# Attention and top-2 experts on one core: table, gate and bias work moved into the attention stage, and a 128x1 memory set behind each dispatch DMA

## The diff under test

The bank of partial results that a query tile doesn't use is lent to one small piece of work per tile. The last rank, the tables, the rows of the tiles, the hidden biases, the gates, the bias products and the factors are put at chosen query tiles of the attention loop. The second biases are laid out so that one transpose and one product serve four token tiles at once, and the bias of v is a 17th row of that table, so v is copied by ScalarE without an addition. The logits are copied out by ScalarE before VectorE adds their bias. The memory set that GpSimd waits for behind each indirect DMA writes 128x1 in place of 128x512. The scaling of weights is spread a little differently: two more of the high parts, and one more of the low parts, are made before the experts. The diff, cut:

```diff
-        SQUARES = {0: (7,), 1: (8,), 2: (9,), 3: (10,), 4: (11,), 5: (12,), 6: (13,), 7: (14,), 8: (15,)}
-        SCALES = {1: (0,), 3: (1,), 6: (2,), 10: (3,)}
-        HIGH = {2: (0,), 3: (1,), 4: (2,), 5: (3,), 6: (4, 5), 7: (6, 7), 10: (8,), 11: (9,), 12: (10,)}
-        HIGH_LATE = {0: (11,), 2: (12,), 4: (13,), 6: (14,), 8: (15,)}
-        LOW = {3: (0,), 4: (1,), 5: (2,), 6: (3,), 7: (4, 5), 8: (6,), 9: (7,), 11: (8,), 12: (9,)}
-        LOW_LATE = {0: (10,), 1: (11,), 3: (12,), 5: (13,), 7: (14,), 9: (15,)}
+
+
+        SQUARES = {0: (6,), 1: (7,), 2: (8,), 3: (9,), 4: (10,), 5: (11,), 6: (12,), 7: (13,), 8: (14,), 9: (15,)}
+        SUMS = {1: 0, 3: 1, 6: 2, 10: 3}
+        HIGH = {2: (0,), 3: (1,), 4: (2,), 5: (3,), 6: (4,), 7: (5,), 8: (6,), 9: (7,), 10: (8, 9), 11: (10,), 12: (11,),
+                13: (12,)}
+        HIGH_LATE = {0: (13,), 2: (14,), 4: (15,)}
+        LOW = {3: (0,), 4: (1,), 5: (2,), 6: (3,), 7: (4,), 8: (5,), 9: (6,), 10: (7,), 11: (8,), 12: (9,), 13: (10,)}
+        LOW_LATE = {0: (11,), 1: (12,), 2: (13,), 4: (14,), 6: (15,)}
+        BIAS = {7: 0, 8: 1, 9: 2, 11: 3}
...
+            sp.wait_ge(dense_clear, 1)
+            for i in range(G):
+                a = DENSE * i
+                sp.dma_start(b2rows[a:a + E, i, :], b2).then_inc(b2_in, 16)
+                sp.dma_start(b2rows[a + E:a + E + 1, i, :], bv.rearrange("(a d) -> a d", a=1)).then_inc(b2_in, 16)
...
+            pool.memset(b2rows[:, :, :], 0.0)
+            pool.memset(dense[:, :, :], 0.0)
+            step(pool.memset(tick[:, :], 0.0))
+            pool.memset(dense[:, :, E:E + 1], 1.0).then_inc(dense_clear, 1)
...
-                    step(pool.memset(tick[:, :], 0.0))
+                    step(pool.memset(tick[:, 0:1], 0.0))
...
+            def lg_copy(g):
+                act.wait_ge(logits_done, g + 1)
+                nc.scalar.copy(raw_lg[:, G * g:G * g + G, :],
+                               pO[g % 2][:, 0:G * E].rearrange("p (t e) -> p t e", e=E)).then_inc(lg_copied, 1)
...
+            for g in range(NG):
+                act.wait_ge(proj_done, 2 * NG + g + 1)
+                nc.scalar.copy(v[:, G * g:G * g + G, :],
+                               pA(g).rearrange("p (t d) -> p t d", t=G)).then_inc(v_copied, 1)
...
+                    if t == 1:
+                        exponentials()
+                    if t == 5:
+                        denseT_copy()
...
-                dve.wait_ge(logits_done, g + 1)
-                dve.tensor_tensor(lg[:, here, :], pO[0][:, 0:G * E].rearrange("p (t e) -> p t e", e=E),
-                                  brb[:, None, :].broadcast_to([P, G, E]), ALU.add).then_inc(lg_done, 1)
-                dve.wait_ge(lg_done, g + 1)
+                dve.wait_ge(lg_copied, g + 1)
+                step(dve.tensor_tensor(lg[:, here, :], raw_lg[:, here, :], brb[:, None, :].broadcast_to([P, G, E]),
+                                       ALU.add))
...
             inverse_std(2)
             dve.wait_ge(router_in, 32)
             dve.wait_ge(consts, 1)
+            inverse_std(3)
             choose(0)
-            inverse_std(3)
             rank(0)
-            for g in range(1, NG):
+            for g in range(1, NG - 1):
                 choose(g)
                 rank(g)
-
-            dve.tensor_tensor(ex[:, :, :], lg[:, :, :], top[:, :, 0:1].broadcast_to([P, NT, E]), ALU.subtract)
-            dve.tensor_tensor(gap[:, :], top[:, :, 1], top[:, :, 0], ALU.subtract).then_inc(gap_done, 1)
-
-            total = pO[1][:, E:2 * E]
-
-            step(dve.tensor_scalar(tiles_of[:, 0, :], total, 1.0 / P, 0.5 - 1.0 / (2 * P), ALU.mult, ALU.add))
-            step(dve.tensor_scalar(tiles_of[:, 1, :], tiles_of[:, 0, :], 0.75, float(1 << 23), ALU.max, ALU.add))
-            step(dve.tensor_scalar(tiles_of[:, 0, :], tiles_of[:, 1, :], -float(1 << 23), None, ALU.add))
-            step(dve.tensor_tensor_scan(cum[:, :], ones[:, 0:E], tiles_of[:, 0, :], 0.0, ALU.mult, ALU.add))
-            dve.tensor_tensor(start[:, :], cum[:, :], tiles_of[:, 0, :], ALU.subtract)
-
-            dve.tensor_tensor(erow[:, 2 * TILE_COLS:2 * TILE_COLS + E], total, regions[:, 1, :], ALU.add)
-            dve.tensor_scalar(limit[:, :], total[:, E - 1:E], float((E - 1) * REGION), None, ALU.add)
-
-            def experts_of_tiles():
+            choose(NG - 1)
+
+            def tables():
+                dve.tensor_tensor(ex[:, :, :], lg[:, :, :], top[:, :, 0:1].broadcast_to([P, NT, E]), ALU.subtract)
+                dve.tensor_tensor(gap[:, :], top[:, :, 1], top[:, :, 0], ALU.subtract).then_inc(gap_done, 1)
+
+                dve.wait_ge(total_read, 1)
...
-            dve.wait_ge(consts, 2)
-            experts_of_tiles()
-
-            dve.wait_ge(bias_in, 16)
-            for g in range(NG):
-                dve.wait_ge(proj_done, 2 * NG + g + 1)
-                dve.tensor_tensor(v[:, G * g:G * g + G, :], pA(g).rearrange("p (t d) -> p t d", t=G),
-                                  bvb[:, None, :].broadcast_to([P, G, D]), ALU.add).then_inc(v_copied, 1)
-                if g == 2:
-                    rows_of_tiles()
...
+            def add_bias(t, g, bank):
+
+                dve.wait_ge(b2_done, g + 1)
+                here = slice(G * g, G * g + G)
+                dve.wait_ge(o_read, t)
+                dve.tensor_tensor(xin[:, here, :], bank[:, :].rearrange("p (t d) -> p t d", t=G), xin[:, here, :],
+                                  ALU.add).then_inc(b2_added, 1)
+                dve.wait_ge(b2_added, g + 1)
...
-                    for g in SCALES.get(t + 1, ()):
-                        scales(g, pO[(t + 1) % 2])
+                    if t == 0:
+                        rank(NG - 1)
+                        tables()
+                    if t == 2:
+                        rows_of_tiles()
+                    if t == 4:
+                        bias_table()
+                        gates()
+                    if t == 11:
+                        dve.wait_ge(scale_done, NW)
+                        factors()
+                    if t == 12:
+                        factor_tables()
+                    if t in SUMS:
+                        scales(SUMS[t], pO[(t + 1) % 2])
+                    if t in BIAS:
+                        add_bias(t, BIAS[t], pO[(t + 1) % 2])
...
             project_qk(0)
+            project_qk(1)
             pe.wait_ge(consts, 1)
             ranks(0)
-            project_qk(1)
             x_transposes(3)
             router(2)
             project_qk(2)
             project_qk(3)
+            router(3)
+            project_qk(4)
+            project_qk(5)
             ranks(1)
-            router(3)
-            for n in range(4, 2 * NG):
-                project_qk(n)
-                if n == 5:
-                    ranks(2)
-            for g in range(NG):
-                project_v(g)
-                if g == 0:
-                    ranks(NG - 1)
-                if g == 2:
-                    pe.wait_ge(consts, 2)
-                    pe.wait_ge(spread_done, 1)
-                    pe.matmul(pO[1][:, 0:2 * TILE_COLS], ones[:, :], spread[:, :, :].rearrange("p n t -> p (n t)"),
-                              start=True, stop=True).then_inc(erow_made, 1)
-                if g == 3:
-
-                    pe.wait_ge(b1_in, 16)
-                    pe.wait_ge(onehot_done, 1)
-                    for c in range(NCH):
-                        ins = pe.matmul(pO[0][:, c * TILE_COLS:(c + 1) * TILE_COLS], b1rows[0:E, c:HID:NCH],
-                                        onehot[0:E, :], start=True, stop=True)
-                    ins.then_inc(b1_made, 1)
+            project_qk(6)
+            project_qk(7)
+            project_v(0)
+            project_v(1)
+            ranks(2)
+            project_v(2)
+            project_v(3)
...
+            def dense_transposes(bank):
+                pe.wait_ge(gates_done, 1)
+                for g in range(NG):
+                    ins = pe.transpose(bank[:, g * P:(g + 1) * P],
+                                       dense[:, G * g:G * g + G, :].rearrange("p t e -> p (t e)"), ident[:, :])
+                ins.then_inc(denseT_done, 1)
+
+            def bias_products(g, bank):
+                pe.wait_ge(b2_in, 16 * 2 * G)
+                pe.matmul(bank[:, :], denseT[:, g * P:(g + 1) * P], b2rows[:, :, :].rearrange("p t d -> p (t d)"),
+                          start=True, stop=True).then_inc(b2_done, 1)
...
+            def carry(t, bank):
+                if t and (t in SUMS or t in BIAS or t in (2, 4, 5, 12)):
+                    pe.wait_ge(o_read, t)
+                if t == 0:
+                    ranks(NG - 1)
+                if t == 2:
+                    tile_rows(bank)
+                if t == 4:
+                    hidden_biases(bank)
+                if t == 5:
+                    dense_transposes(bank)
+                if t == 12:
+                    factor_rows(bank)
+                if t in SUMS:
```

(195 more changed lines are left out.)

## What the kernel has to compute

```python
# x: (2, 1024, 128); 16 experts, hidden width 512, two experts per token
xn = layernorm(x)
k = xn @ Wk.T + bk;  q = xn @ Wq.T + bq;  v = xn @ Wv.T + bv
attn = softmax(where(causal, q @ k.T * 128 ** -0.5, -inf)) @ v
logits = xn @ Wr + br
topv, topi = top_k(softmax(logits), 2)
gate = sum(one_hot(topi, 16) * topv[..., None], axis=-2)
y[e] = relu(xn @ W1[e] + b1[e]) @ W2[e] + b2[e]
out = x + attn + sum(gate[e] * y[e] for e in range(16))
```

## Where the time went without the edit

| | us |
|---|---|
| median of 3 runs | 202.74 |
| lowest and highest | 201.43, 204.66 |
| profiled execution, its own time | 202.12 |
| span of the profiled execution | 200.4 |

### Its profile

The page is one execution under the profiler, slowest core; times in us unless marked ns, Lnnn a source line. Parts: engine busy times, 40 slices in busy tenths (PEclk is TensorE's granted clock), DMA queues, the critical chain, the costliest instruction groups (busy, mean ns, idle before and its releaser), DMA issues.

```text
span 200.4 us, 4865 instructions
## 1 busy us (share of the span) xinstructions
PE 167.4 (84%) x1472; PEld 146.8 (73%) x1472; DVE 120.8 (60%) x469; ACT 110.1 (55%) x318; POOL 103.1 (51%) x146
## 2 busy tenths in 40 slices
PE   6797872869998997977999999999999899995500
PEld 6764452836778867766999999999999899864500
DVE  2878579565697976256576655544444544334595
ACT  2556294024898958313878666666766565626000
POOL 7436888888888870000155555554555554560000
PEclk9999699556999999965899999999999999999975
DMA  5799996253111013454352101001100001004933
GB/s 148 144 344 406 407 407 232 66 160 98 43 40 39 27 40 80 90 127 107 83 138 75 37 16 43 27 11 43 40 30 24 30 28 35 24 4 112 297 116 105
DMA packets 23529, 21.65 MB, mean 108 GB/s; under 512 B 3601, under 2 KB 18347, under 8 KB 23504
## 3 DMA queue, kind: packets, MB, share of 16 engines
q1 hardware_dynamic: 20976, 17.10, 28.1%
q0 software_dynamic: 2528, 4.24, 6.1%
HBM read 14.98 MB, written 7.32 MB: 111 GB/s over the span
## 4 chain that ended last, share of the span: by engine, by line
PE 68%; DVE 19%; issue 5%; ACT 3%; DMA 2%; another core or an unknown queue 1%; POOL 0%; DVEq 0%; ACTq 0%
PE pO L1060 20%; PE pS L909 7%; PE pO L944 7%; PE pS L1048 6%; PE pS L1050 5%; PE pS L1049 5%; DVE xin L779 5%; PE pT L924 4%; PE pO L984 3%; PE pT L1018 2%; ACT xT L509 2%; PE pS L837 2%; DMA xin<-in_L_attn_x 2%; DVE slots L551 1%
## 5 line engine op out<-in xcount | busy, mean ns | idle before, releaser
L396 POOL DMA_INDIRECT pairs_dram<-ybuf,pair x47 | 46.2, 984 | 60.2 <-DVE ybuf L756 49.1
L509 ACT ACTIVATE xT<-pS,b1t 128x128 f32<-128x128 f32 x188 | 53.5, 370 | 33.5 <-PE pS L1050 32.7
L1060 PE MATMUL pO<-w,xT 128*128 x376 | 52.3, 283 | 0.4 <-DVE ybuf L756 0.4
L1060 PEld LDWEIGHTS pO<-w,xT 128*128 128x128 f32 x376 | 46.0, 193 | 0.6 <-issue 0.6
L1048 PE MATMUL pS<-xT,w1hi 128*128 128x128 f16 x188 | 35.5, 225 | 2.0 <-DVE xT L749 1.0
L388 POOL DMA_INDIRECT slots_dram<-rows,slotrow x32 | 31.9, 997 | 10.0 <-POOL tick L390 8.6
L1049 PE MATMUL pS<-xT,w1hi 128*128 128x128 f16 x188 | 35.5, 225 | 0.0
L1050 PE MATMUL pS<-xT,w 128*128 128x128 f16 x188 | 35.5, 225 | 0.0
L748 DVE CAST xT<-pT 128x128 f16<-128x128 f32 x47 | 13.7, 291 | 36.0 <-PE pT L1018 34.1
L1048 PEld LDWEIGHTS pS<-xT,w1hi 128*128 x188 | 21.7, 115 | 3.0 <-issue 1.6
L1049 PEld LDWEIGHTS pS<-xT,w1hi 128*128 x188 | 21.8, 116 | 0.1
(11 more groups left out here) (143 smaller groups left out, 246.6 us busy)
## 6 DMA issues: line engine op xcount, KB each, us to landing
w<-in_L_ffn_W SPq DMA_DIRECT2D x8, 1024.0 KB, 11.1
slots<-slots_dram SPq DMA_DIRECT2D x47, 65.0 KB, 1.9
slots<-pairs_dram SPq DMA_DIRECT2D x8, 256.0 KB, 4.9
slots_dram<-slots SPq DMA_DIRECT2D x16, 65.0 KB
xin<-in_L_attn_x SPq DMA_DIRECT2D x4, 256.0 KB, 3.4
out<-xin SPq DMA_DIRECT2D x8, 128.0 KB, 1.8
pairs_dram<-ybuf,pair POOLq DMA_INDIRECT x47
slots_dram<-rows,slotrow POOLq DMA_INDIRECT x32
```

The source lines that it names most:

```text
L396: pool.indirect_dma_start(pairs_dram, bass.IndirectOffsetOnAxis(ap=pair[:, j:j + 1], axis=0), ybuf[:, j % NYB, :], None, bounds_check=NT * ...
L509: ins = nc.scalar.activation(hid[:, j % NHB, here], pA(j)[:, here], ACT.Relu, bias=b1t[:, c, j:j + 1])
L1060: ins = pe.matmul(pO[r % 2][:, 0:D], hid[:, r % NHB, c * P:(c + 1) * P], second_weights(r, c), start=(c == 0), stop=(c == NCH - 1))
```

## Measured

New time over old: 1.068, so slower.

The changed kernel takes 215.92 us (median of 10 runs, 214.13 to 218.41) against 203.60 us for the kernel before, measured beside it: the ratio is 1.068, with an interval of 1.061 to 1.074. It is slower by 7%. Its profiled execution has a span of 212.2 us, 11.8 us more than before.

What follows compares the result with a forecast made beforehand. One engine after another was taken to bound the kernel: VectorE's tables, TensorE's attention, then bias products and factors passed between engines. 202.7 - 22.9 + 12 - 1.5 gave about 190.5 us, between 184 and 198.

Steps and rivals of the forecast that it cites:

- the set behind each dispatch DMA: GpSimd's dispatch: the memory set, 538 ns, falls below 0.1 us, so 32 of them save about 14 us.
- The prediction's own way to a slower time: Attention loop: a dozen carried steps each stall over 2 us, growth 28 us instead of 12, about 207 us; slower: chance 0.04.
- 22.9 us of tables, gates, bias products and factors off the path: Before and behind the attention: both stretches, 12.1 and 10.8 us, leave the path.
- 12 back into the attention: Inside the attention: moved work returns 10 us, and 2 more for the later third rank behind more projections.
- about as forecast (12.1): Before the attention, 30.64 to 42.78 us: VectorE makes tables while attention waits; these 12.1 us leave the path.
- counted well: VectorE's work returning inside the attention: some 5 us of tables and 1 of ranks.
- VectorE's copy and gates: VectorE inside the attention: the hidden-bias copy and the gates, 2.5 us of about 12 in all.
- What the clock gave back: TensorE's granted clock, half to two thirds around 35 to 48 and 88 to 97 us: gives back 1 to 2.
- the 62 that were forecast: Dispatch on GpSimd: ends near 62 us instead of near 75, before the experts start, and stays off the path.

## Review

### Why the prediction was wrong

The forecast was 190.5 us, between 184 and 198, with a chance of 0.9 for faster by over 2%; the kernel took 215.92 us, 6.8% more than the kernel before.

**The main cause is the memory set.** The prediction was that the set behind each dispatch DMA would fall below 0.1 us, that 32 of them would save 14 us of GpSimd's time, and that this would stay off the path. The saving was nearly as said (538 to 113 ns, 13.6 us). What failed is the step from there: the set was taken for a cost and nothing else, and it was the spacing of the DMAs, whose effect on the other engines was put at nothing. At 1.35 us from start to start, instead of 1.78, TensorE's signals came up to 12.0 us late (from the end of a matmul's record to its semaphore's event), and three waits for them make 18.0 us of the chain. With nothing but the set put back the changed kernel took 198.82 us instead of 215.92, 0.973 of the kernel before instead of 1.068; with nothing but the narrow set the kernel before took 225.66 us, 1.106 of itself. From 1.068 to 0.973, or to 0.965 with a set as long on one partition, is a factor of 1.10 to 1.11, so the narrow set costs the same tenth in either order of work. It also explains why the time came out on the slower side. The prediction's own way to a slower time was that each of a dozen steps carried into the attention stalls its loop by over 2 us, so that the attention grows by 28 us instead of 12. With a set as long as before, in the same order of work, it grew by 20.9 us (below), and the kernel was still faster than the one before.

**It is the time between the DMAs.** Behind each DMA of the changed kernel a 128x512 set (1.78 us from start to start), a 1x512 set (1.76), a 128x256 set (1.57) and four 128x1 sets (1.82) all leave every signal that the trace holds on time, within 0.02 us; two 128x1 sets (1.50) leave delays of up to 2.8 us, and one (1.35) of 12.0. Neither the bytes that a set writes nor the length of one set matters in these runs. The transfers don't pile up either: from 32 us on, the last packet of each dispatch DMA ends 1.9 us after the DMA's start on GpSimd in the changed kernel, and 1.9 to 2.5 us after it in the kernel before; up to 32 us it is 2.9 to 5.5 us in the one and 2.7 to 5.7 in the other.

**How far the trace tells what is late.** TensorE's next products have started by their records while the signals of earlier ones are still out; the profile can't say whether these products themselves were late or only their signals. The Trainium skill's page "Perfetto Trace Analysis", section "Tensor Engine Instruction (MATMUL, LD_WEIGHTS)", says that the end shown for a matmul is estimated, and that the semaphore goes out only when PSUM has acknowledged the bytes. By that rule the delay may lie in the array, in PSUM or in the signal's way, and the trace agrees that end and signal can part, by 12.0 us here. In the kernel before with the narrow set VectorE's signals were late too, by up to 1.2 us, so not all of the delay is TensorE's own. The mechanism in the chip is open.

**Of the moved work more came back than was said.** The prediction put 22.9 us of tables, gates, bias products and factors off the path and 12 back into the attention. The changed kernel with a memory set of 1x512, one partition, took 197.74 us and shows the move without the delays: the first exponentials of the attention start at 30.03 us instead of 43.08, 13 us earlier, about as forecast (12.1); but the first expert starts at 89.02 instead of 91.95, only 2.9 earlier. From the first exponential to the first expert it takes 59.0 us where the attention alone took 38.1 (43.08 to 81.20). So 20.9 us came back, and not 12, and the gain is about 3% (0.965 to 0.974 with the four long pauses) instead of 6. The start in the kernel before:

```profile
43.08 0.47 ACT probs L469 x2
```

Where they stand, in the chain of waits of the kernel with the 1x512 set:

```profile
30.03 0.47 ACT probs L506 x2
...
34.31 0.19 DVE base L604
...
39.20 0.62 DVE spread L661
39.82 0.59 DVE pS L728
...
51.62 2.08 PE pO L941 x8
53.72 0.36 DVE b1raw L672
...
55.40 0.44 DVE slots L681
...
89.02 0.25 PE pS L1115
```

The last rank and the tables, 34.31 to 39.82, are 5.5 us in a row on VectorE, counted well. The hidden biases and the gates, 51.6 to 55.9, are 4.3 us in a row, 2.08 of them TensorE's hidden biases, where the prediction counted 2.5 for VectorE's copy and gates. The bias products are 4.8 us: with them left out the first expert starts at 84.20. That leaves some 6 us, an amount worked out and not isolated by a run. TensorE's granted clock may hold a part of it, and so may the two high parts and the one low part of the experts' weights that are now made before the experts and not among them; no run tells them apart. The stretches of the attention (start to end, length, busy us and instructions of PE, PEld, DVE, ACT and POOL, granted clock, share of the DMA engines, GB/s):

```profile
27.00:43.00 16.00, 8.58 (x38) 5.56 (x38) 10.53 (x56) 8.00 (x24) 13.49 (x19) 0.84 0.38 141
43.00:56.00 13.00, 12.93 (x65) 9.74 (x65) 7.41 (x28) 8.27 (x19) 10.77 (x16) 0.89 0.36 104
56.00:70.00 14.00, 11.34 (x71) 9.58 (x70) 8.83 (x28) 7.58 (x19) 11.77 (x17) 0.80 0.19 58
```

**What the clock gave back was not isolated.** It was to give back 1 to 2 us. Up to the start of the experts TensorE stood at its lower level (1.2 of 2.4 GHz) for 27.3 us in the kernel before (21.8 to 25.2, 35.4 to 49.1 and 86.6 to 96.9 us), and for 13.7 us with the 1x512 set (31.0 to 34.4, 41.2 to 44.6 and 54.9 to 61.7). These 13.7 us are now all inside the attention, which in the kernel before ran at full speed from 49 to 86 us. The first two falls follow stretches in which TensorE waited, 2.3 us for the first exponentials and 4.7 for the tables. The third does not: from 44.6 to 54.9 us TensorE was busy for 10.23 of 10.30 us, 2.06 of them with the hidden biases, whose products have 16 rows, and its wait for the gates came after the fall. What this is worth in time no run shows.

**What held.** The dispatch stayed off the path by its end: in the changed kernel it is over at 63.5 us, near the 62 that were forecast, and with the 1x512 set its last DMA starts at 71.7 us and the first expert at 89.0.

### What to carry to other kernels

An instruction that does nothing useful may be setting the pace of something. Before it is shortened, look at what the engine starts next, how far apart, and who runs beside it: here 0.43 us less between two indirect DMAs cost a tenth of the time on an engine that shares no instruction with them. When a chain of waits shows a releaser that the profile can't name, compare the end of the producer's record with its semaphore's event, engine by engine, and change one suspect alone. Work moved into another stage's gaps has to be priced as a chain, engine to engine and at the clock that is then granted, not by the busy share of one engine.

### What the runs showed of the hardware that was not expected

Indirect DMAs started by GpSimd 1.35 us apart, with data of 128 rows of 520 bytes each, held TensorE's semaphores back by up to 12.0 us (29.0 in the kernel before with the narrow set), at 1.50 us by up to 2.8, and at 1.57 us and more not at all (0.02). In the changed kernel the events of the other engines that the trace holds were on time; in the kernel before with the narrow set VectorE's came up to 1.2 us late.

The Trainium skill's page "SBUF — State Buffer", section "SBUF: two separate sides", says that within the engine side only the port pair of VectorE and GpSimd is contended and that TensorE's ports never wait on anyone. No run here looked at ports, and none shows whether one has a part in the delay.

A memory set of 512 elements takes 514 ns on one partition and 538 on 128, so a short pause on GpSimd can be had without writing much.
